# Flamingo layers on one core: query packing of the second attention by batch, B's load in two places

## Chip, cores and metric

One core of a Trainium2 chip runs one program. The metric is the time of an execution in device microseconds (us); of several runs the median counts. All times of instructions below are us from the start of the span of one profiled execution.

## The reference

Four residual steps over x of 4 batches x 256 tokens x 256 columns. Steps one and two are a product with block-quantised context and a mixture of eight experts. Steps three and four are what the text is about:

```python
# step three: cross attention, 16 heads of 16 columns (8 pairs of heads)
x = rmsnorm(layernorm(x), norm_w)
q = (x @ wq.T);  k = (memory_tokens @ wk.T);  v = (memory_tokens @ wv.T)   # split in heads
attn = softmax(where(mask, einsum('blhd,bmhd->bhlm', q, k) * scale, -inf))
out = einsum('bhlm,bmhd->blhd', attn, v) @ wo.T
return sigmoid(x @ wg.T) * out
# step four: 64 rank-16 maps, the four with the longest arrows are taken
vecs = einsum('arh,bsh->bsar', A, x);  idx = top_k(norm(vecs), 4)
delta = einsum('bsa,ajr,bsr->bsj', routes, B, v)
return x @ W.T + bias + delta
```

## The kernel before

The program is written engine by engine: TensorE, VectorE, ScalarE, GpSimd and SyncE (SP) each have a list of instructions of their own, and semaphores between them. There is no planner; the order of every list is the order in which it is written. All plain transfers are issued by SP, one after another, so a wait of SP holds every transfer written behind it, and all of them go to one hardware queue.

The second attention works batch by batch (b = 0 to 3, called batches one to four here) and in each batch through eight pairs of heads. Queries and keys of float32 are split in a high and a low part, and the parts of a pair lie stacked on the partitions: 48 rows for one head, 48 for the other, from partition 64 on. [...] For chunk 1 a transfer has 128 KB in runs of 1 KB, for chunk 2 it has 256 KB in runs of 2 KB. TensorE waits on the count of `s_qpk`, one semaphore for each chunk.

For a batch, `scores` (L1952) makes the scores of a pair with tokens on the partitions, VectorE takes their maxima (L1510), and when all eight pairs are done TensorE transposes the maxima (`max_transposes`, L1961), VectorE splits them in two parts (L1523, L1525, semaphore `s_nmc`), and SP writes them as further rows beside the packed queries (`max_rows`, L602, four transfers of 8 KB, semaphore `s_nmd`). Then `scores_T` (L1971) makes the scores again, keys on the partitions and with the maximum taken off by the added rows; ScalarE takes the exponentials (L1085), `pv` (L1985) multiplies by the values, and ScalarE copies the result (L1104).

TensorE's list (`attention`, L2031) interleaves the two: while pair hp of batch b goes through `scores_T`, the scores of the pair five ahead are made for the maxima of the next batches. `pair_ahead` says which: at pair 3 of batch b it is pair 0 of batch b + 2. There TensorE waits, if b is 0, for the packing of chunk 2 (L2039); right behind, at the end of pair 3, stand the transposes of the maxima of batch b + 1. In batch two the scores are made twice over (`score_groups`). At pair 0 of each batch TensorE waits for the maximum rows of that batch (L2036).

The order on SP around the change is: store and pack chunk 1, store chunk 2, the maximum rows of batch one, pack chunk 2, the load of `W` for step four (L607, 256 KB), the two halves of the load of `B` (L609, 512 KB each, in runs of 64 bytes), and then for batches two to four the maximum rows, with `inverses_through_memory` of batch b - 2 ahead of them for batches three and four: the sums of the exponentials are written to memory (L614), read in another order (L616), and when VectorE has inverted them (L617) written (L618) and read spread over the partitions (L621). `W` and `B` are first used by TensorE's `map_weights` (L1886, transposes at L1897) of number 4 and up, the first of them in pair 5 of batch three, behind waits for `W` and both halves of `B` (L1892, L1893).

Of the kernel before, what the change touches and what calls it, by code (L numbers as in the profile page):

```python
# [16 lines left out]
P = 128  # L17
B, S, D = 4, 256, 256
T = B * S // P
TB = S // P  # L20
KD = D // P
# [20 lines left out]
CHUNKS = [range(0, 2), range(2, 4), range(4, 8)]  # L42
# [10 lines left out]
NH, HD = 16, 16  # L53
# [6 lines left out]
Q_PART = (0, 0, 1)  # L60
# [17 lines left out]
def pair_ahead(b, hp):  # L78

    return (b + 1, AHEAD + hp) if hp < NP - AHEAD else (b + 2, hp - (NP - AHEAD))  # L80
# [18 lines left out]
def score_groups(b):  # L99

    return (1, 2, 2)[b]
# [12 lines left out]
def flamingo(nc, a):  # L114
    out = a["out"]
    ctx = ExitStack()
    with ctx:
# [3 lines left out]
        def sem(name):  # L121
            return ctx.enter_context(nc.semaphore(name))

        def dram(name, shape, dt=F32):
            return nc.dram_tensor(name, shape, dt, kind="Internal").ap()
# [145 lines left out]
        def rows_of(x, i, first, end):  # L271

            return x[i * ROW_HALF + first:i * ROW_HALF + end].bitcast(F32)
# [104 lines left out]
        QP_d = dram("query_parts", [2, D, B * S])  # L378
# [67 lines left out]
        s_x3n = sem("x3n_done")  # L446
        s_x3T, s_x3Tc = sem("x3n_transposed"), sem("x3n_transposes_copied")
        s_q, s_qh, s_qp = sem("q_done"), sem("q_high_done"), sem("q_parts_done")
        s_qst, s_qpk = ([sem(f"{x}{h}") for h in range(len(CHUNKS))] for x in ("q_parts_stored", "q_packed"))
        s_last = sem("last_tile_added")  # L450
        s_ffb = sem("ffn1_B_landed")
        s_A, s_D0, s_r, s_rp, s_an = (sem(x) for x in ("pv_copied", "sums_gathered", "sums_inverted", "inverses_spread", "halves_normalised"))
# [24 lines left out]
        def _(sp):  # L477
# [78 lines left out]
            with sp.If(0 < n_over):  # L556
                with sp.Fori(0, NOV) as i:
                    with sp.If(i < n_over):
                        sp.wait_ge(s_ov_tiles, i + 1)
                        e = sp.value_load(eid_i[0:1, bass.ds(i, 1)], min_val=0, max_val=E_N - 1)  # L560
                        h = KD * M_F
# [15 lines left out]
            def store_queries(h, tiles):  # L577

                part = slice(tiles[0] * P, (tiles[-1] + 1) * P)
                sp.wait_ge(s_qp, KD * (h + 1))  # L580
                for j in range(2):
                    sp.dma_start(QP_d[j].rearrange("(c p) t -> p c t", p=P)[:, :, part], q_halves[j][:, :, part]).then_inc(s_qst[h], 16)

            def pack_queries(h, tiles):

                part = slice(tiles[0] * P, (tiles[-1] + 1) * P)
                sp.wait_ge(s_qst[h], 32)
                for n, j in enumerate(Q_PART):
                    for i in range(2):
                        sp.dma_start(rows_of(Qp, i, n * HD, (n + 1) * HD)[:, :, part],  # L590
                                     QP_d[j].rearrange("(h i d) t -> i d h t", i=2, d=HD)[i][:, :, part]).then_inc(s_qpk[h], 16)

            store_queries(1, CHUNKS[1])
            pack_queries(1, CHUNKS[1])
            store_queries(2, CHUNKS[2])

            def max_rows(b):

                sp.wait_ge(s_nmc, b + 1)
                for j in range(2):  # L600
                    for i in range(2):
                        sp.dma_start(rows_of(Qp, i, ROWS_S + j, ROWS_S + j + 1)[:, :, bass.ds(b * S, S)], mT[i * NP:(i + 1) * NP, j, :].bitcast(F32)).then_inc(s_nmd, 16)  # L602

            max_rows(0)
            pack_queries(2, CHUNKS[2])

            sp.dma_start(w_raw, a["L1_ffn_W"].rearrange("(t p) d -> p t d", p=P)).then_inc(s_ffw, 16)  # L607
            for j in range(KD):
                sp.dma_start(b_raw[:, j, :].rearrange("p (a r) -> p a r", r=NR),  # L609
                             a["L1_ffn_B"][:, j * P:(j + 1) * P, :].rearrange("a p r -> p a r")).then_inc(s_ffb, 16)  # L610
            def inverses_through_memory(b):

                sp.wait_ge(s_A, NC * b + NC)
                sp.dma_start(SUM_d.rearrange("(c j) l -> j c l", j=HC), attn[b % 2][HD:P:32, :, :]).then_inc(s_sumst, 16)  # L614
                sp.wait_ge(s_sumst, 16 * (b + 1))
                sp.dma_start(sums, SUM_d.rearrange("h (i x) -> (h i) x", x=NH * S // P)).then_inc(s_sum, 16)  # L616
                sp.wait_ge(s_r, b + 1)  # L617
                sp.dma_start(INV_d.rearrange("h (i x) -> (h i) x", x=NH * S // P), sums).then_inc(s_inv, 16)  # L618
                sp.wait_ge(s_inv, 16 * (b + 1))
                for j in range(HC):  # L620
                    sp.dma_start(inv_wide[j * 32:(j + 1) * 32, :, :],  # L621
                                 INV_d.rearrange("(c j) l -> j c l", j=HC)[j:j + 1, :, :].to_broadcast([32, NC, S])).then_inc(s_invw, 16)

            for b in range(1, B):
                if b >= 2:
                    inverses_through_memory(b - 2)
                max_rows(b)
            inverses_through_memory(B - 2)

            def store(t):  # L630
# [1045 lines left out]
        def _(pe):  # L1676
# [15 lines left out]
            for n, bank in enumerate((0, 1, 6, 7)):  # L1692
                c, h = n // 2, n % 2
# [13 lines left out]
            for t in range(T):  # L1707
                b = t // TB
# [116 lines left out]
            for n in range(NSTEP + LAG):  # L1825
                e, j = n // JF, n % JF
# [113 lines left out]
            def scores(b, hp, groups=1):  # L1940

                g, at = b * NP + hp, pair_banks(b, hp)
                if g >= 2:
                    pe.wait_ge(s_mx, g if g == NP else g - 1)
                if b == 1 and hp == 0:
                    pe.wait_ge(s_nmc, 1)
                    pe.wait_ge(s_qpk[1], 16 * 2 * len(Q_PART))
                for again in range(groups):
                    for lt in range(TB):
                        for i in range(2):  # L1950
                            rows = slice(i * ROW_HALF, i * ROW_HALF + ROWS_S)
                            last = nc.tensor.matmul(psum[at + i][:, lt * S:(lt + 1) * S], Qp[rows, hp, b * S + lt * P:b * S + (lt + 1) * P],  # L1952
                                                    Kp[rows, hp, b * S:(b + 1) * S], start=True, stop=True)
                last.then_inc(s_S, 1)
# [9 lines left out]
            def scores_T(b, hp, i):  # L1964

                g = b * 8 + hp
                if g:
                    pe.wait_ge(s_pt, 2 * g - 1 + i)
                rows = slice(i * ROW_HALF, i * ROW_HALF + ROWS_ST)
                for m in range(TB):  # L1970
                    last = nc.tensor.matmul(psum[2 + i][:, m * S:(m + 1) * S], Kp[rows, hp, b * S + m * P:b * S + (m + 1) * P],  # L1971
                                            Qp[rows, hp, b * S:(b + 1) * S], start=True, stop=True)
                last.then_inc(s_ST, 1)

            def pv(b, c, m):

                if m == 0:
                    pe.wait_ge(s_pt, 2 * (b * 8 + 2 * c + 2))
                    if c == 0:
                        pe.wait_ge(s_vw, b + 1)  # L1980
                    if b * 4 + c >= 1:
                        pe.wait_ge(s_A, b * 4 + c)
                for i in range(HC):
                    r = 32 * i
                    last = nc.tensor.matmul(psum[6][r:r + 32, 0:S], v_wide[:, m, c * HC + i, :],  # L1985
                                            probs[(2 * c + i // 2) % 4][:, i % 2, m, :], start=(m == 0), stop=(m == TB - 1))
                if m == TB - 1:
                    last.then_inc(s_PV, 1)
# [42 lines left out]
            def attention(b, u):  # L2031

                ahead = b + 1 < B
                for hp in range(8):
                    if hp == 0:
                        pe.wait_ge(s_nmd, 64 * (b + 1))  # L2036
                    scores_T(b, hp, 0)
                    if pair_ahead(b, hp) == (2, 0):
                        pe.wait_ge(s_qpk[2], 16 * 2 * len(Q_PART))  # L2039
                    if pair_ahead(b, hp)[0] < B:  # L2040
                        scores(*pair_ahead(b, hp), score_groups(b))
                    scores_T(b, hp, 1)
                    if hp >= 2:
                        pv(b, hp // 2 - 1, hp % 2)
                    elif b:
                        pv(b - 1, 3, hp % 2)
                    for quarter in OUT_STEPS.get((b, hp), ()):
                        out_product(b - 2, u, quarter)
                    if ahead and hp == NP - AHEAD:
                        max_transposes(b + 1)  # L2050
                    if (b, hp) in MAP_STEPS:
                        map_weights(MAP_STEPS[b, hp])
                if not ahead:
                    for m in range(TB):
                        pv(b, 3, m)
                    for quarter in range(TB):
                        out_product(b - 1, 1 - u, quarter)
                    transpose_x4(0, 0, 1, 0)
                    transpose_x4(1, 1, 1, D)
                    for quarter in range(TB, 2 * TB):  # L2060
                        out_product(b - 1, 1 - u, quarter)
# [173 lines left out]
```

## Time and profile before

| | us |
|---|---|
| median of 3 runs | 461.52 |
| lowest and highest | 459.18, 462.1 |
| the profiled execution, its own time | 461.39 |
| span of its profile | 459.5 |
| TensorE busy in the span | 377.3 (82%) |

The span is from the first to the last instruction; the execution's own time has 1.9 us around it. A busy TensorE is not one at its peak, since matmuls overlap. In the rows, PE is TensorE's matmuls, DVE is VectorE, ACT is ScalarE, SPq is SP's sequencer; `out<-in` names the tiles, a number with x counts instructions in a row merged into one line, and a square bracket gives the idle time ahead of an instruction and what ended it. "To landing" is from the issue of a transfer to its semaphore.

### The profile page before, as it was taken

How to read it: one execution, taken by the hardware profiler on the slowest of the kernel's cores; microseconds unless marked ns; L12 is line 12 of the kernel's file. 1: busy time of each engine (PE TensorE's matmuls, PEld its weight loads, DVE VectorE, ACT ScalarE, POOL GpSimd, SP SyncE). 2: the span in 40 equal slices, each digit the busy share in tenths (PEclk: the TensorE clock that was granted, in tenths of full speed). 3: DMA queues.
4: the chain of work that ended last, by engine and by line, in shares of the span. 5: the costliest groups of instructions: out<-in, count | busy, mean ns of one | idle time of the engine just before them, and what ended most of it. 6: DMA issues, size and time to landing. Idle time of an engine off the chain costs nothing.

```text
span 459.5 us, 6931 instructions
## 1 busy us (share of the span) xinstructions
PE 377.3 (82%) x2552; PEld 310.1 (67%) x2552; DVE 288.2 (63%) x558; ACT 235.7 (51%) x444; POOL 142.3 (31%) x140
## 2 busy tenths in 40 slices
PE   0747664699999899999997399849998989999995
PEld 0525552599889798989996275624664557878984
DVE  3997876167686665766632777835664146588871
ACT  1754411367666565767455344515658551646551
POOL 2043314320838335140733000000001110665664
PEclk9896657699999999999998589955699899999999
DMA  8990501403663999799552308695101100000000
GB/s 242 381 325 3 196 20 39 133 21 112 187 221 72 331 210 288 173 223 174 114 118 26 100 2 182 104 126 52 41 18 51 50 2 0 1 20 16 14 23 24
DMA packets 51436, 50.97 MB, mean 111 GB/s; under 512 B 20437, under 2 KB 44039, under 8 KB 51401
## 3 DMA queue, kind: packets, MB, share of 16 engines
q1 hardware_dynamic: 47688, 45.79, 38.3%
q0 software_dynamic: 3712, 4.72, 6.3%
q8 instruction: 21, 0.34, 0.3%
q14 instruction: 15, 0.11, 0.1%
HBM read 39.65 MB, written 10.72 MB: 110 GB/s over the span
## 4 chain that ended last, share of the span: by engine, by line
PE 49%; DVE 17%; DMA 10%; SPq 9%; ACT 6%; POOL 4%; issue 4%; POOLq 0%; ACTq 0%; DVEq 0%
PE PS L1791 4%; PE PS L1793 4%; PE PS L1792 4%; SPq L609 4%; PE PS L2019 4%; DMA W<-in_L_ffn_w_dram 4%; SPq L602 3%; PE PS L1810 3%; PE PS L1812 2%; PE PS L1811 2%; PE PS L1915 2%; DMA W<-in_ctx_dram 2%; POOL SCR L729 2%; PE PS L1985 2%; PE PS L1971 2%
## 5 line engine op out<-in xcount | busy, mean ns | idle before, releaser
L1791 PE MATMUL PS<-xT_high,w_high 128*128 128x288 f32 x224 | 67.5, 301 | 4.1 <-DVE SCR L1377 2.6
L1793 PE MATMUL PS<-xT_high,w_low 128*128 128x288 f32 x224 | 67.4, 301 | 0.0
L1792 PE MATMUL PS<-xT_low,w_high 128*128 128x288 f32 x224 | 67.2, 300 | 0.0
L738 POOL DMA_INDIRECT residual_rows<-W,SM x24 | 38.7, 1611 | 81.9 <-ACT W L959 78.6
L1377 DVE TENSOR_TENSOR SCR<-SCR,PS 128x288 f32<-128x288 f32 x56 | 25.3, 451 | 52.3 <-PE PS L1793 44.8
L1278 DVE TENSOR_TENSOR w_low<-W,w_high 128x896 fp32r<-128x896 f32 x48 | 54.0, 1133 | 0.0
L1510 DVE TENSOR_REDUCE SM<-PS 128x4 f32<-128x1024 f32 x32 | 38.4, 1219 | 21.7 <-PE PS L1952 21.7
L1085 ACT ACTIVATE W<-PS 128x512 f32<-128x512 f32 x64 | 35.5, 597 | 30.1 <-PE PS L1971 29.7
L1791 PEld LDWEIGHTS PS<-xT_high,w_high 128*128 128x128 f32 x224 | 43.4, 194 | 4.5 <-DVE SCR L1377 2.9
L886 ACT ACTIVATE w_high<-W 128x896 fp32r<-128x896 f32 x48 | 45.0, 947 | 2.7 <-DMA W<-in_L_ffn_w_dram 2.7
L1792 PEld LDWEIGHTS PS<-xT_low,w_high 128*128 128x128 f32 x224 | 43.5, 194 | 0.0
L1793 PEld LDWEIGHTS PS<-xT_high,w_low 128*128 128x128 f32 x224 | 43.3, 193 | 0.0
L939 ACT ACTIVATE SCR<-PS 128x288 f32<-128x288 f32 x56 | 22.9, 410 | 39.4 <-PE PS L1793 38.9
L1381 DVE TENSOR_TENSOR hT_low<-SCR,hT_high 128x288 fp32r<-128x288 f32 x56 | 28.4, 507 | 9.8 <-ACT hT_high L945 9.8
L1810 PE MATMUL PS<-hT_high,w_high 128*128 128x288 f32 x112 | 34.5, 308 | 0.0
L1952 PE MATMUL PS<-k_packed,q_packed 49*128 49x256 f32 x172 | 27.0, 351 | 7.6 <-DMA q_packed<-query_parts 5.9
L1811 PE MATMUL PS<-hT_low,w_high 128*128 128x288 f32 x112 | 33.0, 295 | 0.0
L1812 PE MATMUL PS<-hT_high,w_low 128*128 128x288 f32 x112 | 33.0, 295 | 0.0
L743 POOL COPY W<-W 128x512 f32<-128x512 f32 x4 | 2.4, 610 | 97.0 <-PE PS L1985 94.3
L945 ACT ACTIVATE hT_high<-SCR 128x288 fp32r<-128x288 f32 x56 | 24.7, 442 | 14.7 <-DVE SCR L1377 12.1
L1971 PEld LDWEIGHTS PS<-q_packed,k_packed 51*128 51x128 f32 x128 | 20.4, 228 | 17.6 <-ACT W L1085 9.6
L1971 PE MATMUL PS<-q_packed,k_packed 51*128 51x256 f32 x128 | 29.7, 364 | 3.0 <-DMA q_packed<-max_rows 2.7
(280 smaller groups left out, 875.8 us busy)
## 6 DMA issues: line engine op xcount, KB each, us to landing
W<-in_L_ffn_w_dram SPq DMA_DIRECT2D x24, 896.0 KB, 10.4
k_packed<-key_parts SPq DMA_DIRECT2D x6, 512.0 KB
q_packed<-query_parts SPq DMA_DIRECT2D x6, 256.0 KB, 9.3
SCR<-inverses SPq DMA_DIRECT2D x12, 128.0 KB, 2.9
X<-in_x_dram SPq DMA_DIRECT2D x2, 512.0 KB, 3.9
W<-in_ctx_dram SPq DMA_DIRECT2D x1, 1024.0 KB, 8.7
residual_rows<-X SPq DMA_DIRECT2D x1, 1024.0 KB, 4.5
xn_rows<-W SPq DMA_DIRECT2D x1, 1024.0 KB, 4.4
```

Of the source, the lines that this page charges most:

```text
L738: nc.gpsimd.indirect_dma_start(ACC_d[:, :], bass.IndirectOffsetOnAxis(ap=sc_i[0:n, col:col + 1], axis=0), ys[e % 2][0:n, c, :], None, comp ...
L886: nc.scalar.activation(w_hi[e % 2][:, part], wt(e)[:, part], ACT.Copy).then_inc(s_whi, 1)
L1085: nc.scalar.activation(probs[hp % 4][:, i, :, :].rearrange("p m l -> p (m l)"), psum[2 + i], ACT.Exp).then_inc(s_pt, 1)
L1278: nc.vector.tensor_tensor(w_lo[e % RAW][:, part], wt(e)[:, part], w_hi[e % 2][:, part].bitcast(F32), ALU.subtract).then_inc(s_wlo, 1)
L1510: nc.vector.tensor_reduce(by_head[:, :, :, hp], PS[:, at * BANK:(at + 2) * BANK].rearrange("p (i t m) -> p i t m", i=2, t=TB), AX_X, ALU.m ...
L1791: nc.tensor.matmul(dst, hi[:, block], xT_hi[e % 2][:, k, :], start=(k == 0), stop=False)
L1792: nc.tensor.matmul(dst, hi[:, block], xT_lo[e % 2][:, k, :], start=False, stop=False)
L1793: last = nc.tensor.matmul(dst, lo[:, block], xT_hi[e % 2][:, k, :], start=False, stop=(k == KD - 1))
L1810: nc.tensor.matmul(dst, hi[:, block], hT_hi[:, u, :], start=(j == 0), stop=False)
L1811: nc.tensor.matmul(dst, hi[:, block], hT_lo[:, u, :], start=False, stop=False)
L1812: last = nc.tensor.matmul(dst, lo[:, block], hT_hi[:, u, :], start=False, stop=(j == JF - 1))
L1971: last = nc.tensor.matmul(psum[2 + i][:, m * S:(m + 1) * S], Kp[rows, hp, b * S + m * P:b * S + (m + 1) * P], Qp[rows, hp, b * S:(b + 1) * ...
```

## The change

The queries of batches three and four are still stored together, but packed by two calls of six transfers each, the third batch's first, each with 128 KB in runs of 1 KB and a semaphore of its own. TensorE waits for batch three's where it waited for both, and for batch four's at the same pair one batch later. The load of `W` keeps its place behind the packing. The first half of `B` moves behind the maximum rows of batch two, the second half behind those of batch three.

```diff
-        s_qst, s_qpk = ([sem(f"{x}{h}") for h in range(len(CHUNKS))] for x in ("q_parts_stored", "q_packed"))
+        s_qst = {h: sem(f"q_parts_stored{h}") for h in (1, 2)}
+        s_qpk = {b: sem(f"q_packed_of_batch{b}") for b in range(1, B)}
...
-            def pack_queries(h, tiles):
-
-                part = slice(tiles[0] * P, (tiles[-1] + 1) * P)
-                sp.wait_ge(s_qst[h], 32)
+            def pack_queries(b):
+
+                part = slice(b * S, (b + 1) * S)
+                sp.wait_ge(s_qst[min(b, 2)], 32)
                 for n, j in enumerate(Q_PART):
                     for i in range(2):
                         sp.dma_start(rows_of(Qp, i, n * HD, (n + 1) * HD)[:, :, part],
-                                     QP_d[j].rearrange("(h i d) t -> i d h t", i=2, d=HD)[i][:, :, part]).then_inc(s_qpk[h], 16)
+                                     QP_d[j].rearrange("(h i d) t -> i d h t", i=2, d=HD)[i][:, :, part]).then_inc(s_qpk[b], 16)
 
             store_queries(1, CHUNKS[1])
-            pack_queries(1, CHUNKS[1])
+            pack_queries(1)
             store_queries(2, CHUNKS[2])
...
             max_rows(0)
-            pack_queries(2, CHUNKS[2])
+            for b in (2, 3):
+                pack_queries(b)
 
             sp.dma_start(w_raw, a["L1_ffn_W"].rearrange("(t p) d -> p t d", p=P)).then_inc(s_ffw, 16)
-            for j in range(KD):
+            def load_B(j):
+
                 sp.dma_start(b_raw[:, j, :].rearrange("p (a r) -> p a r", r=NR),
                              a["L1_ffn_B"][:, j * P:(j + 1) * P, :].rearrange("a p r -> p a r")).then_inc(s_ffb, 16)
+
...
                 if b >= 2:
                     inverses_through_memory(b - 2)
                 max_rows(b)
+                if b <= KD:
+                    load_B(b - 1)
             inverses_through_memory(B - 2)
...
                     scores_T(b, hp, 0)
-                    if pair_ahead(b, hp) == (2, 0):
-                        pe.wait_ge(s_qpk[2], 16 * 2 * len(Q_PART))
+                    if pair_ahead(b, hp) in ((2, 0), (3, 0)):
+                        pe.wait_ge(s_qpk[b + 2], 16 * 2 * len(Q_PART))
```

## Rows read from the trace of the kernel before

**Rows 1.** The page, the span in 40 slices: TensorE's granted clock in tenths

```profile
PEclk9896657699999999999998589955699899999999
```

**Rows 2.** The chain that ended last, in order of time: start, length, what

```profile
294.58 16.77 SPq L609
311.39 4.25 SPq L602
```

**Rows 3.** TensorE in order of time, 300 to 349: start, length, instructions, idle before

```profile
300.03 0.79 PE L1971 MATMUL PS<-q_packed,k_packed 51*128 51x256 f32 x2
306.69 0.80 PE L1952 MATMUL PS<-k_packed,q_packed 49*128 49x256 f32 x4 [5.86 <-DMA q_packed<-query_parts]
...
313.71 0.58 PE L1971 MATMUL PS<-q_packed,k_packed 51*128 51x256 f32 x1
...
315.88 0.58 PE L1971 MATMUL PS<-q_packed,k_packed 51*128 51x256 f32 x1
...
317.04 1.08 PE L1985 MATMUL PS<-W 128*32 128x256 f32 x8
319.00 0.58 PE L1971 MATMUL PS<-q_packed,k_packed 51*128 51x256 f32 x1 [0.89 <-DMA q_packed<-max_rows]
...
321.60 0.58 PE L1971 MATMUL PS<-q_packed,k_packed 51*128 51x256 f32 x1
...
332.57 0.38 PE L1971 MATMUL PS<-q_packed,k_packed 51*128 51x256 f32 x1
...
334.05 0.38 PE L1971 MATMUL PS<-q_packed,k_packed 51*128 51x256 f32 x1
...
336.24 0.38 PE L1971 MATMUL PS<-q_packed,k_packed 51*128 51x256 f32 x1 [0.63 <-DMA q_packed<-max_rows]
...
348.80 0.66 PE L1897 MATMUL PS<-ident,W 128*128 128x128 f32 x4
```

**Rows 4.** SP's issues in order of time, 290 to 347: start, length, transfers

```profile
290.75 2.80 SPq L590 DMA_DIRECT2D q_packed<-query_parts  x6
293.59 0.43 SPq L607 DMA_DIRECT2D W<-in_L_ffn_W_dram  x1
...
324.74 0.58 SPq L614 DMA_DIRECT2D sums<-SCR  x1
...
332.21 2.72 SPq L602 DMA_DIRECT2D q_packed<-max_rows  x4
340.82 0.58 SPq L614 DMA_DIRECT2D sums<-SCR  x1
...
346.11 0.34 SPq L618 DMA_DIRECT2D inverses<-SM  x1
```

**Rows 5.** Line L590, first and last issue and landing: batch two, then three and four

```profile
L590 SPq DMA_DIRECT2D q_packed<-query_parts x6: 320/430/433, 278.2 to 280.5; - x6
DMA to landing us min/median/max: 3.2/4.8/5.9
...
L590 SPq DMA_DIRECT2D q_packed<-query_parts x6: 430/431/437, 290.7 to 293.1; - x6
DMA to landing us min/median/max: 5.1/9.3/13.5
```

**Rows 6.** Line L609, both halves of B: ns on SP, first and last issue, landing

```profile
L609 SPq DMA_DIRECT2D W<-in_L_ffn_B_dram x2: 469/8620/16772, 294.1 to 294.6; - x2
...
DMA to landing us min/median/max: 18.2/20.5/22.8
```

**Rows 7.** VectorE in order of time: the second part of batch two's maxima

```profile
309.93 0.41 DVE L1525 TENSOR_TENSOR max_rows<-PS,max_rows 16x256 fp32r<-16x256 f32 x1
```

**Rows 8.** Stretches: busy us of each engine, then the granted clock, DMA share, GB/s

```profile
298.00:298.50 0.50, 0.50 (x7) 0.45 (x6) 0.50 (x1) 0.50 (x2) 0.00 (x0) 0.91 0.92 102
329.00:330.00 1.00, 1.00 (x16) 0.50 (x10) 1.00 (x2) 0.50 (x2) 0.00 (x0) 0.93 0.10 16
```

## The prediction

> **What bounds the kernel now.** I read first the page's forty slices, in the line of TensorE's granted clock [rows 1]: the clock is near full from slice 9 on but for three dips, and the widest of them is slices 27 to 29 (of 11.5 us each, so from 299 on), where the second attention runs. Next the chain of work that ended last [rows 2]: inside that dip it does not run through an engine. For 16.77 us it stands on SP at L609, the second load of B, and for 4.25 us more on L602, the first of the maximum rows that SP issues next. Then TensorE's own order of time [rows 3] shows what this does to TensorE: it idles 5.86 us before 306.69, released by a transfer of packed queries, and 0.88 us between the end of L1985 (317.04 + 1.08 = 318.12) and 319.00, where maximum rows release it. SP's order of time [rows 4] and the landings of the transfers [rows 5, 6] tell why. Both waits stand in front of TensorE, which is bound by itself in between (every pair of heads follows the one before it without a gap), so an idle microsecond there is one of the span, unless something else is late at the same place.
>
> The first wait: before the pair with which the third batch begins, TensorE asks for all packing of batches three and four, six transfers of 256 KB. They are issued from 290.75 on; the first lands 5.1 us after its issue, at 295.85, the last 13.5 us after its own at 293.1, at 306.6 [rows 5]. That is (306.6 - 295.85) / 5 = 2.15 us a transfer. TensorE goes on at 306.69.
>
> The second wait: the maxima of batch two are ready when VectorE's L1525 ends, 309.93 + 0.41 = 310.34 [rows 7]. SP is held on the second B until 311.39, and its first row transfer then takes 4.25 us [rows 2] where four take 2.72 later (at 332.21) [rows 4]. They land just before 319.0.
>
> **The change, part by part.**
>
> *Six transfers become twelve of half the size, batch three ahead.* The nearest rows are the six transfers of 128 KB of batch two, of the same form and half the length: the first lands 3.2 us after 278.2, at 281.4, the last 5.9 us after its issue at 280.5, at 286.4 [rows 5], so (286.4 - 281.4) / 5 = 1.0 us each. Half the bytes, half the time: the pace goes by bytes. The first of batch three should land about 5.1 - 2.15/2 = 4.0 us after its issue, at 294.8, and the sixth 5 x 1.0 to 5 x 1.075 later, at 299.8 to 300.2. TensorE asks for them when its pair L1971 ends, 300.03 + 0.79 = 300.82 [rows 3]. So the wait of 5.86 us goes whole, with 0.6 us to spare. Bounds: at 1.0 us a piece 299.8; with a time that doesn't fall at all when the size halves, 306.6 as before, and nothing is saved. I take the first, as two measured sets agree on it. Batch four's six land by 300.2 + 6 x 1.075 = 306.7; TensorE asks for them a whole batch later. On SP the six more issues cost 2.7 us (six took this in rows 5: 280.5 + 0.43 - 278.2); SP is done with them and with W by about 296.8 and next has work at 304.5, so this is hidden.
>
> A rule of the Trainium skill speaks against the split: its page "DMA: Bandwidth & Descriptors", section "Rules for kernel authors", wants small transfers coalesced, and its section "Bandwidth" gives 0.95 us for 64 KB and 6.15 us for 1 MB. On the line through these a half transfer would take 1.3 against 2.0 us, a ratio of 0.65 (an estimate from that page); here it would mean 1.40 us each, the first at 295.85 - 0.75 = 295.1, batch three at 302.1, a wait of 1.3 us left and 456.0 us in all. The trace has 1.0 against 2.15, a ratio of 0.47, so the sum does without it.
>
> *B's two loads leave the place ahead of the maximum rows of batch two.* The maxima come 5.86 us earlier, at 310.34 - 5.86 = 304.5. SP has been idle since 296.8 and issues at once. Where SP was free, at 332.21, it took 336.24 - 332.21 = 4.0 us from issue to TensorE [rows 3, 4]; that makes 308.5. Ahead in the queue are batch four (306.7) and W (256 KB, two pieces' time: 308.8), so 310 at the latest. TensorE gets there at 318.12 - 5.86 = 312.26: the wait of 0.88 us goes too, with 2 us to spare. Late next is TensorE itself.
>
> *Where B now stands.* The first part comes at 307.2, after the rows, the second after the next rows. One B load took 0.47 us on SP where the queue had room, and 16.77 us behind the other one [rows 6]; alone I take 0.47. The second's landing (294.6 + 22.8 = 317.4) less the end of its issue (311.39) bounds the transfer at 6.0 us. First part: landed by about 308.8 + 6.0 = 314.8; SP's next work, the sums at L614, is due at 324.74 - 6.74 = 318.0 [rows 4], so it is covered by 3 us. Second part: next rows at 332.21 - 6.74 = 325.5, issued by 328.2, landed by 334.7; the next sums are due at 340.82 - 6.74 = 334.1: at worst 0.6 us of it sticks out, and the chain sums, inverse, spread has a wait for VectorE in it that ends at 346.11 whatever SP does. I take 0. B is asked for at 348.80 - 6.74 = 342.1 [rows 3], 7 us after it has landed; were that cover gone, its cost would be the delay one for one.
>
> *TensorE's clock.* It falls to half (1.2 GHz) at 298.4 and comes back at 329.1 [rows 8] (0.91 over half a us is 0.09 us at half, before its end; 0.93 over one is 0.14 us, at its start). It fell while TensorE was still at work with gaps, before the long wait, so I do not count on the change keeping it. It came back in batch two's fourth pair, about 10 us after 319.00. A pair takes 321.60 - 319.00 = 2.60 us at half and 334.05 - 332.57 = 1.48 us at full clock [rows 3]. I take the same pairs at half clock as before, so that the rest shifts whole.
>
> **Sum.** 5.86 + 0.88 = 6.74 us off the profiled execution's 461.39 us (span 459.5 and 1.9 us around it), which stands 0.13 us under the median of the runs shown: 454.7 us. Everything behind 319.00 keeps its order and distances.
>
> **Rivals.**
>
> 1. *The clock comes back sooner or does not fall.* For: TensorE no longer stands still from 300.8 to 306.7. Against: the fall precedes that wait, and the busy pairs at half clock from 306.7 to 318.1 did not end it. Worth at full clock from 300.8 on: five pairs of batch one, 5 x (315.88 - 313.71 - 1.48) = 3.5 us, and four of batch two, 4 x 1.12 = 4.5 us: 446.7 us; half of it 450.7. Chance 0.10.
>
> 2. *The clock comes back later*, since it reacts to what stands where in time: four more pairs of batch two at half clock, 4 x 1.12 = 4.5 us: 459.2 us, little changed. For: it took 10 us of a dense stretch before. Against: the stretch is the same. Chance 0.09.
>
> 3. *Slower: a transfer has a time of its own whatever its size.* At 2.15 us each, batch three lands when all did before (no gain there), batch four at 306.6 + 6 x 2.15 = 319.5, W 2 us later, and the maximum rows, queued behind both, release TensorE at about 321.5 in place of 319.0: 463.9 us. It is slower than before from (319.0 - 295 - 2) / 11 = 2.0 us a transfer on. Against: 1.0 measured. Chance 0.04. That the change does not do what it says is this case below 2.0 us. (The Trainium skill's page "DMA: Bandwidth & Descriptors", section "Bandwidth", has a part of a transfer's time that doesn't fall with its size; this rival is that part taken for the whole.)
>
> 4. *SP is held by each B load by itself*, 16.8 us each: for it, L609's row; against it, its first issue of 0.47 us. The first part would end at 324.0, the sums start 6.0 us late, and with them the next rows, for which TensorE waits already (0.63 us before 336.24). The second part would make the next sums some 11 us late, 9 after VectorE's share. 454.7 + 15 = 470 us. Chance 0.03.
>
> The rest, 0.74, is the forecast, with a range of its own of 452.7 to 456.9: 0.7 us for the landing of batch three, and one and a half for where the clock's changes fall.
>
> **How the numbers follow.** The likeliest, the higher half of rival 1 and most of rival 2 make 449.5 to 459.5. Faster by over 1% (under 456.9; 1% is about what a measurement of this kernel tells from no change): 0.70 of the forecast's 0.74 and 0.08 of rival 1, 0.78 together. Within 1%: the rest of these, rival 2 and rival 3, 0.18. Slower by over 1%: rival 4 and a little more, 0.04.
>
> **What would show it.** Right: no idle time of TensorE at the first L1952 of batch three and none at the first L1971 of batch two; six pack transfers landing by 300 and 1.0 us apart; L609 short on SP, twice, with some 20 us between; the sums of batch one stored at about 318 and TensorE's clock up at about 322. Wrong: a wait for packed queries of over 2 us (rival 3), L609 long again (rival 4), or a stretch at half clock whose length in pairs differs from before (rivals 1 and 2).

## The result

The changed kernel takes 448.62 us in the median of 4 runs (447.74 to 449.57), the one before 461.81 us beside it: a ratio of 0.9733, with an interval of 0.9686 to 0.9781. Two later sets of runs of the same kernel gave 0.9782 [0.9740, 0.9824] and 0.9753 [0.9691, 0.9816]. Forecast were 454.7 us and a range of 449.5 to 459.5. The direction was right; the gain is 10 to 13 us where 6.7 was forecast, and the first median lies 0.9 us under the range. The medians of the two later sets are 449.61 and 448.61 us, one just inside the range and one under it, so how far the number misses depends on the set; the mechanism misses in all three profiles of the kernel. (The ratios leave out runs that stand apart from a kernel's others; where a median and a ratio below don't agree, that is why.)

The profiled execution took 447.74 us, its span is 446.0. The two waits went as forecast. TensorE in order of time around the places of [rows 3], where the pack wait stood before 306.69 and the wait for maximum rows before 319.00 (TensorE's line numbers are six higher than before):

```profile
299.52 1.08 PE L1991 MATMUL PS<-W 128*32 128x256 f32 x8
300.53 0.58 PE L1977 MATMUL PS<-q_packed,k_packed 51*128 51x256 f32 x1
300.54 0.58 PE L1958 MATMUL PS<-k_packed,q_packed 49*128 49x256 f32 x1
...
302.70 0.60 PE L1967 MATMUL PS<-ident,SM 128*16 128x128 f32 x2
303.23 0.58 PE L1977 MATMUL PS<-q_packed,k_packed 51*128 51x256 f32 x1
...
304.38 0.95 PE L1991 MATMUL PS<-W 128*32 128x256 f32 x8
305.26 0.38 PE L1977 MATMUL PS<-q_packed,k_packed 51*128 51x256 f32 x1
...
309.25 0.38 PE L1977 MATMUL PS<-q_packed,k_packed 51*128 51x256 f32 x1
...
318.02 0.74 PE L1958 MATMUL PS<-k_packed,q_packed 49*128 49x256 f32 x8 [0.53 <-DVE SM L1516]
...
324.19 0.38 PE L1977 MATMUL PS<-q_packed,k_packed 51*128 51x256 f32 x1 [1.25 <-DMA q_packed<-max_rows]
```

The pair that begins batch three's scores (300.53) has no idle time, and batch two (309.25) follows batch one without any. What was not forecast is in the durations: a first product of a pair takes 0.58 us up to 303.23 and 0.38 from 305.26 on. The clock came back there. Stretches of half a us, the granted clock in the third column from the end, to set beside [rows 8]:

```profile
298.00:298.50 0.50, 0.50 (x5) 0.45 (x4) 0.50 (x2) 0.42 (x1) 0.00 (x0) 0.75 1.18 156
304.50:305.00 0.50, 0.50 (x8) 0.08 (x8) 0.50 (x1) 0.50 (x2) 0.00 (x0) 0.50 0.00 0
305.00:305.50 0.50, 0.50 (x11) 0.24 (x5) 0.50 (x1) 0.20 (x1) 0.00 (x0) 0.92 0.00 0
```

Half clock from 298.25 to 305.08, 6.8 us, where before it was 298.4 to 329.1, 30.7 us. (0.75 over half a us is 0.25 us at half at its end; 0.92 is 0.08 us at its start. The stretches below are read in the same way.)

SP in order of time, beside [rows 4], and the landings of the pack transfers (`pack_queries`, L591; chunk 1 of the code is batch two, chunk 2 batches three and four) and of B (L612), beside [rows 5, 6]:

```profile
291.13 5.65 SPq L591 DMA_DIRECT2D q_packed<-query_parts  x12
296.82 0.43 SPq L609 DMA_DIRECT2D W<-in_L_ffn_W_dram  x1
304.22 2.69 SPq L603 DMA_DIRECT2D q_packed<-max_rows  x4
306.96 0.44 SPq L612 DMA_DIRECT2D W<-in_L_ffn_B_dram  x1
312.76 0.59 SPq L618 DMA_DIRECT2D sums<-SCR  x1
...
320.16 2.72 SPq L603 DMA_DIRECT2D q_packed<-max_rows  x4
322.92 0.44 SPq L612 DMA_DIRECT2D W<-in_L_ffn_B_dram  x1
328.77 0.58 SPq L618 DMA_DIRECT2D sums<-SCR  x1
```
```profile
L591 SPq DMA_DIRECT2D q_packed<-query_parts x12: 430/431/437, 291.1 to 296.3; - x12
...
DMA to landing us min/median/max: 3.2/5.6/8.0
```
```profile
L612 SPq DMA_DIRECT2D W<-in_L_ffn_B_dram x2: 440/440/440, 307.0 to 322.9; - x2
...
DMA to landing us min/median/max: 6.5/6.8/7.2
```

Twelve pack transfers land between 294.3 (291.1 + 3.2) and 304.3 (296.3 + 8.0), 0.9 us apart. Each B load holds SP for 0.44 us and lands in about 7.

Where the 13.5 us between the two spans went, by the first L1971 (L1977) of a stage, from the issue of batch one's maximum rows (287.98 before, 288.37 after):

| stage | before | after | difference |
|---|---|---|---|
| up to the issue of batch one's maximum rows | 287.98 | 288.37 | +0.4 |
| from there to pair 4 of batch one (the pack wait) | 21.40 | 14.86 | -6.5 |
| pair 4 to the start of batch two | 9.62 | 6.02 | -3.6 |
| batch two | 17.24 | 14.94 | -2.3 |
| batch three | 17.71 | 17.80 | +0.1 |
| batch four to the end | 105.55 | 103.99 | -1.6 |

The last row is a further dip of the clock, at 356 before, missing here; in two more profiles of the changed kernel it stands at 341 and 342, and their last stage takes 106.6 us, more than before. So these 1.6 us are luck of this execution and no part of what the change is worth.

In the chain that ended last the hold of SP at L609 and L602 [rows 2] is replaced by TensorE's own work:

```profile
304.45 0.88 PE PS L1991 x8
306.02 0.57 PE PS L1991 x8
...
316.91 1.43 DMA inverses<-SM
320.16 0.67 SPq L603
...
322.24 1.91 DMA q_packed<-max_rows
```

The next thing late is visible too: with TensorE at full clock, the maximum rows of batch three, behind the inverses of batch one on SP, hold it 1.25 us (0.63 before), and VectorE's maxima 0.53 us. Batch two's pairs 0 to 4 take 4.3 us less than before, its last three 2.1 us more.

### The profile page after: what moved, and what is told of

It is laid out like the page before. It is cut to its first block, busy times and chain, and to the rows that moved or that the text cites. A ratio compares the mean times of both kernels' runs of the same rounds, so it can differ in the third digit from the quotient of the medians.

```text
span 446.0 us, 6938 instructions
## 1 busy us (share of the span) xinstructions
PE 367.8 (82%) x2552; PEld 305.0 (68%) x2552; DVE 288.4 (65%) x558; ACT 234.8 (53%) x444; POOL 141.9 (32%) x140
## 4 chain that ended last, share of the span: by engine, by line
PE 57%; DVE 20%; DMA 7%; ACT 6%; issue 4%; POOL 3%; SPq 2%; POOLq 0%; ACTq 0%; DVEq 0%
PE PS L1797 5%; PE PS L1799 5%; PE PS L1798 5%; PE PS L2025 3%; PE PS L1816 3%; PE PS L1818 3%; PE PS L1817 3%; PE PS L1977 3%; PE PS L1991 2%; DMA W<-in_ctx_dram 2%; PE PS L1921 2%; PE PS L1780 2%; PE PS L1958 2%; PE PS L1743 2%; DVE SM L1516 2%
## 5 line engine op out<-in xcount | busy, mean ns | idle before, releaser
L735 POOL DMA_INDIRECT SCR<-xn_rows,SM x24 | 23.9, 994 | 28.2 <-PE PS L1780 15.7
L1977 PE MATMUL PS<-q_packed,k_packed 51*128 51x256 f32 x128 | 25.9, 328 | 2.9 <-DMA q_packed<-max_rows 2.5
L1977 PEld LDWEIGHTS PS<-q_packed,k_packed 51*128 51x128 f32 x128 | 17.4, 196 | 14.4 <-ACT W L1091 6.9
```

## The experiments

All kernels are the changed one with the edit shown, unless it says otherwise. "Theory A" and so on are the names in the expectations. A stretch at half clock is read from one profiled execution of each kernel; the mean granted clock is known for every run. First the question was whether the waits are worth more than their length because they hold the clock down (A), or whether B's new place is worth the rest (B).

**The split alone (e1).** Both loads of B ahead of the maximum rows again:

```diff
+            for j in range(KD):
+                load_B(j)
...
-                if b <= KD:
-                    load_B(b - 1)
```

> The packing is split as in the change, both loads of B stay ahead of the maximum rows of batch two. Theory A (TensorE's standing still at the third batch's first pair is what keeps its clock at half for 30 us; without it the clock is back 7 us after its fall): no wait for packed queries, clock back at about 305 and batch one's pairs done at about 309, as in the changed kernel. But SP is held by the second B until the first has drained (about 310) and its first row transfer until 314, so the maximum rows release TensorE at about 317: a wait of 8 us, in which the clock falls again. About 457 to 461 us. Theory B (the waits are worth their own length and no more, the rest of the gain comes from B having moved): the split alone is worth 5.9 us less what the rows cost, 452 to 456 us, and no change of the clock's low stretch.

458.61 us, ratio 0.9942 [0.9898, 0.9985]. The two B loads take SP 13.29 us, the row transfers behind them 6.31, and TensorE waits at batch two:

```profile
294.36 13.29 SPq L612 DMA_DIRECT2D W<-in_L_ffn_B_dram  x2
307.70 6.31 SPq L603 DMA_DIRECT2D q_packed<-max_rows  x4
```
```profile
308.65 1.08 PE L1991 MATMUL PS<-W 128*32 128x256 f32 x8
315.33 0.58 PE L1977 MATMUL PS<-q_packed,k_packed 51*128 51x256 f32 x1 [5.60 <-DMA q_packed<-max_rows]
```

So the time that the split saves is lost again in the second wait, as theory A had it, and the two halves of the change need each other. But A's other half failed: the clock fell at 293.2 and came back at 320.5 only. The wait of 5.60 us for the maximum rows lies in this stretch, but TensorE had by then worked at half clock for 16.5 us without standing still for the queries, from 293.2 to the end of batch one at 309.7 (308.65 + 1.08):

```profile
293.00:293.50 0.50, 0.31 (x2) 0.31 (x4) 0.50 (x2) 0.43 (x1) 0.00 (x0) 0.73 1.18 119
...
320.50:321.00 0.50, 0.50 (x12) 0.48 (x10) 0.35 (x1) 0.34 (x1) 0.31 (x1) 0.96 0.00 0
```

**B alone (e2).** The kernel before with only B moved:

```diff
-            for j in range(KD):
-                sp.dma_start(b_raw[:, j, :]...
+            def load_B(j):
+                sp.dma_start(b_raw[:, j, :]...
...
                 max_rows(b)
+                if b <= KD:
+                    load_B(b - 1)
```

> Packing in one call of six as before, the two loads of B moved as in the change. Theory A: TensorE still stands still from 300.8 to 306.7, the clock is back only in batch two at about 328, only the wait for maximum rows (0.9 us) goes: 460 to 461 us. Theory B: the clock's low stretch is shorter by half or more, since B no longer moves beside batch one's pairs: 452 to 455 us.

458.12 us, ratio 0.9912 [0.9850, 0.9975]; four runs from 453.3 to 461.7. In the profiled execution, the longest of them, the wait for the queries stands and the half clock lasts from 295.9 to 330.0, 34.1 us; what the clock did in the shortest (453.3 us, with the highest mean clock of the four, 0.913) no profile shows:

```profile
305.71 0.80 PE L1956 MATMUL PS<-k_packed,q_packed 49*128 49x256 f32 x4 [4.91 <-DMA q_packed<-query_parts]
```
```profile
295.50:296.00 0.50, 0.50 (x8) 0.32 (x6) 0.50 (x1) 0.00 (x0) 0.00 (x0) 0.88 1.01 127
...
330.00:330.50 0.50, 0.50 (x10) 0.18 (x4) 0.50 (x1) 0.29 (x1) 0.00 (x0) 0.99 0.90 250
```

B's place is worth some 4 us by itself by the ratio (1 to 7 by its interval), 2.6 by the medians. The time lies between what the two theories expected, and the interval reaches into theory B's 452 to 455 us, so e2 alone does not rule it out; e3 and e4 below speak against it.

**The wait put back in two lengths (e3, e4).** At the first pair of batch three TensorE also waits for all, or for the first three, of batch four's transfers:

```diff
                     if pair_ahead(b, hp) in ((2, 0), (3, 0)):
                         pe.wait_ge(s_qpk[b + 2], 16 * 2 * len(Q_PART))
+                    if pair_ahead(b, hp) == (2, 0):
+                        pe.wait_ge(s_qpk[3], 16 * 6)
```

(e4 gives the first three transfers a semaphore of their own and waits for that.)

> The changed kernel, but TensorE waits at the third batch's first pair for all twelve pack transfers, as before. They land by 304.3, so it stands still for about 3.3 us. [...] Theory B: 448.6 + 3.3 = 452 us, half clock for 10 us.

> The changed kernel, but TensorE waits at the third batch's first pair for three of batch four's six pack transfers too: a stand-still of about 1.2 us. Theory A: if the clock reacts to how long TensorE stands still, this short one leaves the return where it was or one step later: 449.8 to 452 us. If any wait there delays it into batch two, 455 to 457 us. Theory B: 449.8 us.

Measured 454.84 us, 0.9887 [0.9845, 0.9929], and 453.05 us, 0.9844 [0.9804, 0.9884]. The stand-still and the half clock, e3 and then e4:

```profile
304.09 0.80 PE L1958 MATMUL PS<-k_packed,q_packed 49*128 49x256 f32 x4 [4.08 <-issue]
```
```profile
294.50:295.00 0.50, 0.50 (x7) 0.50 (x8) 0.50 (x1) 0.11 (x1) 0.00 (x0) 0.72 1.13 127
315.00:315.50 0.50, 0.50 (x10) 0.15 (x4) 0.50 (x1) 0.20 (x1) 0.00 (x0) 0.80 1.56 145
```
```profile
301.95 0.80 PE L1959 MATMUL PS<-k_packed,q_packed 49*128 49x256 f32 x4 [0.79 <-issue]
```
```profile
296.00:296.50 0.50, 0.40 (x6) 0.18 (x4) 0.50 (x1) 0.13 (x1) 0.00 (x0) 0.74 1.21 141
306.00:306.50 0.50, 0.50 (x8) 0.00 (x0) 0.50 (x1) 0.50 (x2) 0.00 (x0) 0.52 0.00 0
```

Idle 4.08 us with 20.5 us at half clock (294.7 to 315.2), idle 0.79 us with 10.2 us (296.2 to 306.5), none with 6.8 us. The mean clocks of all eight runs agree: 0.898 to 0.909, where 13 of the changed kernel's 14 runs have 0.909 to 0.922. Against the changed kernel's 448.6 the waits cost 6.2 and 4.4 us. For the short wait that is more than its length (its fastest run, 452.01 us, lies 1.3 us above the slowest of the 14); for the long one the excess of 2 us is within the noise of the ratios. Both times lie above theory B's sums of 452 and 449.8 us, and e4's lies in none of the ranges expected. In neither did the clock stay low into batch two: it was back at the end of batch one.

**More work instead of less waiting (f2, f3, g4, g5, g2, f4).** Since e1 had the clock low without a wait for the queries, a theory C was formed: batch one's pairs at half clock lie close to what brings the clock back, and denser pairs would do it always. A theory E put it on the work that fills the array. f1 is the changed kernel again.

> The changed kernel as it is, once more, with more runs. Theory A as first put (no stand-still, so the clock is always back some 7 us after its fall) gives 448 to 449 us and a mean granted clock of 0.916 to 0.919 in every run. Theory C (batch one's pairs at half clock lie so close to what brings the clock back that it depends on where the clock's changes fall on the work; the split alone did not get it back there) gives a spread: some runs with a clock of 0.90 to 0.91 and 450 to 454 us.

449.61 us, six runs at 448.3 to 450.7 us; the mean clock of five is 0.909 to 0.919, that of the sixth (450.7 us) 0.893. So theory A's "in every run" fails. The early return is frequent, and by that one mean clock not certain; the run has no profile to show it.

The edits, cut to the lines that matter:

```diff
 # f2
-    return (1, 2, 2)[b]
+    return (2, 2, 2)[b]
 # f3: f2 and
-                scores(1, hp)
+                scores(1, hp, 2)
 # f4: (1, 1, 2)[b]; g2: (1, 1, 1)[b]
 # g4, in scores, for batch one's pairs; g5 also for scores(1, 3) and scores(1, 4)
+                    nc.tensor.matmul(psum[at][:, 0:S], ident[:, :], wo_wT[:, 0, :], start=True, stop=True)
```

> The changed kernel with the scores that are made beside batch one's pairs made twice over (they are thrown over each other, nothing else is new), as batch two's and three's are. Theory C: denser pairs bring the clock back early whatever falls where: clock 0.916 or more in every run, 446 to 449 us, and less spread than the changed kernel. Theory A: the clock is back early anyhow, so the added matmuls cost time at half clock, three pairs of 0.4 us: 449 to 450 us.

> As the one before, and the scores of the last two pairs made ahead of batch one twice over as well, where TensorE has gaps of 0.3 to 0.6 us behind VectorE's maxima. If the thin stretch ahead of 298 is what makes the clock fall, it does not fall at all now: batch one's pairs at 1.3 to 1.5 us from the start, 2 to 3 us off the changed kernel: 445 to 447 us. If it still falls: as the one before, 447 to 450 us.

> The changed kernel with batch two's scores made once. Theory C: with less work in a pair the clock falls in batch two or does not come back there: clock under 0.91, 452 to 458 us. Rival: once the waits are gone the doubling does nothing, and the pairs of batch two are shorter by up to 0.2 us: 446 to 448.6 us.

> The changed kernel with all scores made once (batch two's and three's doubling gone). Theory E (what brings the clock back is work that fills the array, the values' products and the transposes; the thin score products, 49 and 51 rows, don't, and doubling them thins the rest out): time as the changed kernel or less, 447 to 451 us. Theory C (density of any work): the clock falls in batches two and three: 453 to 458 us.

> The changed kernel with one product of 128 rows by 128 columns, read by nobody, ahead of the scores made beside each of batch one's pairs: about the time of the doubled scores of f2_batch_one_scores_twice. Theory E: the clock is back within 7 us of its fall or does not fall, in all runs: 447 to 450 us, spread under 2 us, where the doubled thin scores gave 448 to 459. Theory C: as those, 452 to 455 us in the median.

> As the one before, and one such product ahead of each of the two scores made last before batch one. Theory E: the clock does not fall at 298 any more or is back sooner: 446 to 449 us. Theory C: as f3_no_fall, 452 us.

| kernel | median us, lowest to highest | ratio to before |
|---|---|---|
| f2, batch one's scores twice | 454.79, 448.4 to 458.6 (12 runs) | 0.9892 [0.9850, 0.9933] |
| f3, and the two before it | 452.47, 449.1 to 455.0 | 0.9836 [0.9777, 0.9895] |
| f4, batch two's once | 451.06, 448.7 to 454.3 | 0.9821 [0.9766, 0.9877] |
| g2, all once | 449.79, 448.5 to 450.4 | 0.9774 [0.9705, 0.9843] |
| g4, a full product beside batch one's pairs | 462.12, 449.3 to 465.7 (11 runs) | 0.9817 [0.9767, 0.9866] |
| g5, and before the two ahead of it | 453.34, 452.5 to 455.4 | 0.9847 [0.9780, 0.9915] |

Of the times expected for these six, only theory E's for g2 held. g4's runs fall in two groups: five took 449.3 to 454.4 us with mean clocks of 0.924 to 0.935, above every run of the changed kernel, and six 462.1 to 465.7 us with 0.888 to 0.896. Its one profile is of the longest run and stayed at half clock from 296.0 to 336.9, with such products in every pair of batch one; no profile shows the shorter ones.

Theory C's promise that denser pairs always bring the clock back falls with f2, where 5 of 12 runs have a mean clock under 0.909, and theory E's spread under 2 us with g4. f2's only profile, of its fastest run, has 10.2 us at half clock, and a pair there costs 2.6 us in place of 2.17. f3's clock fell at 293.9 all the same, for 10.2 us. The full product of g5 held the fall back to 323, in batch two; the clock fell again in batch four. Most of what g5 lost is the price of the product itself: ahead of the scores it separates products that run side by side elsewhere (300.53 and 300.54 in the rows of the result), and a pair takes 2.30 us at full clock (303.36 to 305.66) where the changed kernel's take 1.3 to 1.5. So batch one takes 17.1 us without any half clock in it, against 13.9 with 6.8 us of it. Without any doubling (g2) the time is that of the changed kernel, though the clock came back after 13.7 us and fell again at 320.0, late in batch two, for 6.8 us. What mix of work the clock asks for is not settled by these runs.

**The stand-still filled (g3).** The kernel before, with both waits, but TensorE makes products that nobody reads while it waits for the queries:

```diff
                     if pair_ahead(b, hp) == (2, 0):
+                        pe.wait_ge(s_mx, 2 * NP - 1)
+                        for _ in range(12):
+                            nc.tensor.matmul(psum[pair_banks(2, 0)][:, 0:S], ident[:, :], wo_wT[:, 0, :], start=True, stop=True)
                         pe.wait_ge(s_qpk[2], 16 * 2 * len(Q_PART))
```

> The kernel BEFORE with its wait of 5.9 us, in which TensorE now makes twelve products of 128 rows by 128 columns that nobody reads (into a bank that the next scores write over). The wait for the queries and the one for maximum rows stay. If TensorE's standing still is what keeps the clock low afterwards: clock back by about 306 to 309, batch one's last pairs at 1.3 to 1.5 us, but B's loads still hold the maximum rows until 319, so batch one's gain goes into that wait and the clock may fall in it: 457 to 460 us. If standing still has nothing to do with it: 460 to 461 us and a low stretch of some 30 us.

460.28 us, ratio 0.9980 [0.9931, 1.0030].

```profile
300.97 7.56 PE L2041 MATMUL PS<-W,ident 128*128 128x256 f32 x24
308.46 0.50 PE L1952 MATMUL PS<-k_packed,q_packed 49*128 49x256 f32 x4
...
318.00 0.38 PE L1971 MATMUL PS<-q_packed,k_packed 51*128 51x256 f32 x1 [2.44 <-DMA q_packed<-max_rows]
```
```profile
295.00:295.50 0.50, 0.38 (x2) 0.38 (x4) 0.50 (x2) 0.36 (x1) 0.00 (x0) 0.53 1.11 111
305.00:305.50 0.50, 0.50 (x3) 0.46 (x2) 0.00 (x0) 0.00 (x0) 0.00 (x0) 0.73 1.15 226
```

The clock is back at 305.3, inside the filled wait, 10.2 us after its fall; in the kernel before it was 329.1. The last four pairs of batch one then take 1.25 to 1.5 us, and TensorE waits 2.44 us for the maximum rows that B still holds. The mean clocks of its ten runs are 0.890 to 0.925, those of the kernel before beside it 0.865 to 0.906. The waits and transfers are the kernel before's, and the long stretch at half clock is gone once TensorE works through the first wait. These are full products, so g3 does not show that any work would do. The time does not move, because the second wait, the surplus of products and a new fall of the clock take it back (the clock is at half from 318.9 to 322.3, and from the issue of batch one's rows, at 287.38 here, to 308.46 it is 21.1 us, against 18.7 with the wait unfilled).

**Half of B ahead again (h1), and repeats (h2, h3).** Open was whether B's traffic beside batch one's pairs kept e1's clock low.

```diff
+            load_B(0)
...
-                if b <= KD:
+                if b == KD:
                     load_B(b - 1)
```

> The changed kernel with B's first half back ahead of the maximum rows of batch two, where one load alone has room in the queue; the second half stays where the change put it. If B's traffic beside batch one's pairs kept the clock low in the split alone: clock at or under 0.906, 452 to 456 us. If it was only where the clock's changes fell: as the changed kernel, 448.3 to 450.7 us and a clock of 0.909 to 0.919, and B's second half alone was the hold on SP.

> The split alone once more. If where the clock's changes fall decides, some of its runs have the clock back in batch one (mean clock 0.91 or more) and TensorE still waits for the maximum rows: 455 to 459 us in all of them, as at first. If B's traffic decides, the clock is at or under 0.906 in every run.

> The changed kernel once more on the same chip: 448 to 451 us, mean clock 0.909 to 0.919 in most runs. Under 448 or over 452 in the median would say that the two sets of its runs so far were not typical.

h1: 451.72 us, 0.9824 [0.9767, 0.9881], between the two ranges expected. In the profile the clock came back 6.8 us after its fall (296.15 to 302.98), beside B's first half, which landed at 311.1. Up to 305 the transfers moved about as much in h1 (127 to 144 GB/s in stretches of 3 us from 296 on) as in e1 (123 to 158) and in the changed kernel (124 to 142), so B's traffic is not what kept e1 from the early return. But the rows of batch two take SP 6.21 us in place of 2.69 behind one B load, TensorE waits 2.98 us for them, and the clock falls again, from 313.2 to 323.5:

```profile
311.67 0.38 PE L1978 MATMUL PS<-q_packed,k_packed 51*128 51x256 f32 x1 [2.98 <-DMA q_packed<-max_rows]
```
```profile
302.50:303.00 0.50, 0.50 (x6) 0.10 (x2) 0.50 (x1) 0.13 (x1) 0.00 (x0) 0.52 1.22 137
313.00:313.50 0.50, 0.50 (x8) 0.34 (x4) 0.50 (x1) 0.35 (x1) 0.00 (x0) 0.72 0.00 0
```

h2, the split alone again: 459.66 us, 1.0005 [0.9958, 1.0052], ten runs at 456.3 to 467.8 us, mean clock 0.909 at most. Nine of the ten are at or under 0.906, as its expectation had it for B's traffic, but the long second wait is in all of them too. Its profile has the half clock from 294.6 to 332.1: 16.5 us of work to the end of batch one, a wait of 5.01 us for the maximum rows, and the rest in batch two. h3, the change: 448.61 us with mean clocks of 0.911 to 0.922.

TensorE's instructions are the same in e1, h2, g2, h1, f4 and the changed kernel up to the end of batch one, and a pair at half clock takes the same 2.17 us in e1 (298.30 to 300.47) and in the changed kernel (300.53 to 302.70). In e1 and h2 the clock fell 7.8 us after the issue of batch one's maximum rows, in g2 and h1 8.1, in f4 8.4 and in three profiles of the change 9.8 to 10.0; the first two did not get it back in batch one, g2 after 13.7 us, the others after 6.8. Where the fall stood at about the same place, the stretch is longer with an idle time than without: 20.5 us in e3 (8.1), 10.2 in e4 (8.4), 30.7 in the kernel before (10.4). So a stand-still lengthens the half clock, as the mean clocks of e3 and e4 say too, and something else does as well. Why the fall stands where it does was not found, nor whether that is the something else.

## Why the prediction was wrong, and where it was right

*The pack wait.* Right. The pieces landed 0.9 us apart where 1.0 was taken, against 2.15 for twice the bytes, so the pace does go by bytes, and the wait went whole. The stage to pair 4 is 6.5 us shorter: 5.86 of idle time and some 0.7 more; the rows suggest that this is the first products, which ran one behind the other after the wait (the four at 306.69 in [rows 3]).

*The Trainium skill's rule on small transfers* (page "DMA: Bandwidth & Descriptors", section "Rules for kernel authors"). From two figures of that page's section "Bandwidth" the prediction had made an estimate of 1.40 us a half transfer; the trace disagrees, with twelve of them 0.9 apart. The page gives these figures for loads to 128 partitions issued from GpSimd; the transfers here go to 16 rows and are issued by SP, so it is the estimate that does not carry over.

*B's place.* Right in what it costs: rows issued at 304.22 (304.5 forecast), B at 0.44 us on SP (0.47) and landed after 6.5 to 7.2 us (6.0), the next sums and B's use not held up. The cover of 3 us ahead of the sums was not there, since at full clock they come sooner: they are stored at 312.76 where 318.0 was forecast, 0.7 us before B's first half lands (306.96 + 6.5), and the later ones at 328.77, 1.3 us before the second (322.92 + 7.2). Neither took longer on SP for it (0.59 and 0.58 us). e1 and h1 show that each half of B had to go: with both ahead the rows cost a wait of 5.6 us, with one 2.98. Rival 4 did not occur, nor rival 3.

*The step that failed* is the clock's: "I take the same pairs at half clock as before, so that the rest shifts whole." In place of it the half clock lasted 6.8 us, ended in pair 4 of batch one and was not there in batch two. That is 3.6 - 0.88 = 2.7 us in batch one's last pairs and 2.3 in batch two, 5 us that the sum of 6.74 lacks; with the dip of the last stage that came and went (1.6 us, luck) and 0.2 in the other stages it makes the 13.5. It is rival 1, at a chance of 0.10 and 446.7 to 450.7 us. The argument held against it was that the busy pairs from 306.7 to 318.1 had not ended the half clock. But those pairs stood behind a stand-still; they did not show what the same pairs do without one. That the fall came before the wait was right, and beside the point: what the wait changes is how long the half clock lasts, as e3, e4 and g3 show from three sides. It is not all of it. In e1 and h2 the same pairs, without that stand-still, stayed at half clock for 16.5 us, so the argument was not empty, and why the changed kernel gets the clock back after 6.8 us and these two do not stays open.

*Late next.* "TensorE itself" was right for batch one. For batch two it was not: at full clock VectorE's maxima and the maximum rows of batch three are late there, and 2.1 us of 4.3 went back.

*The range* left out the faster part of rival 1 (446.7 to 449.5 us). That rival's mechanism was named, and its price was near (3.5 and 4.5 us, where 2.7 and, before the part given back, 4.3 were measured); its chance of 0.10 looks too low, since all three profiles of the changed kernel show it.

## What to carry to other kernels

When a wait of TensorE goes, its price can be more than its length, by what it does to the clock behind it: look at the granted clock after the wait, price the pairs behind it at both levels, and don't take a stretch that followed a stand-still as a sample of what runs without one. Of two waits in a row on one engine the second can take back what the first gave: each of the two edits alone is worth 0 to 4 us here by the ratios, both together 10 to 13. And a large load of many small pieces belongs behind the short transfer that somebody waits for, also when it takes only half a us to issue: with one half of B ahead (h1) the rows still cost a wait of 2.98 us.

## What the runs showed of the hardware

Not expected was how differently long the granted clock stays at half (1.2 in place of 2.4 GHz) after the fall at the start of batch one. With the same instructions and no idle time behind the fall it was 6.8 us in five profiles (three of the change, f4 and h1) and 13.7 in g2; in e1 and h2 TensorE worked for 16.5 us at half clock and had not got it back when the next wait came. With an idle time it was 10.2 us (0.79 us idle, e4; f2 and f3, which have more products and no idle time, had 10.2 as well), 20.5 (4.08, e3) and 30.7 (5.86, the kernel before). An idle time lengthens it, and is not the only thing that does. Waits of 2.98 us (h1) and 2.44 us (g3) at full clock were followed by a new fall, of 10.2 and 3.4 us. And in g3 full products in place of the wait brought the clock back after 10.2 us, though nobody reads them.

The four row transfers of 8 KB take SP 2.7 us with no load of B ahead of them, 6.21 behind one load of B in 64-byte runs (h1) and 6.3 behind the second of two (e1): what such a load costs on SP falls on the transfers behind it more than on itself (0.44 us).
